# Loads of the feed-forward weight tiles issued by GpSimd instead of SyncE, in an eight-core attention and gated feed-forward layer

**Profile.** The page is one execution under the profiler, slowest core; times in us unless marked ns, Lnnn a source line. Parts: engine busy times, 40 slices in busy tenths (PEclk is TensorE's granted clock), DMA queues, the critical chain, the costliest instruction groups (busy, mean ns, idle before and its releaser), DMA issues.

```text
span 7004.5 us, 79619 instructions; the slowest of 8 cores (6947.6 to 7004.5 us)
## 1 busy us (share of the span) xinstructions
PE 5684.0 (81%) x30072; PEld 2853.5 (41%) x30072; DVE 1361.3 (19%) x2330; ACT 1686.8 (24%) x3084; POOL 21.5 (0%) x43
## 2 busy tenths in 40 slices
PE   0158888888788775999998499999999995999998
PEld 0122233233233233766766233333333333766765
DVE  0321121022012014112111311222111214112111
ACT  0413323322322301111111333333343311111111
POOL 0000000000000000000000000000000000000000
PEclk9678888888878787999999799999999997999999
DMA  9631011011101122667666300000000022667666
GB/s 108 208 99 32 23 29 28 26 29 25 40 15 28 36 74 53 155 148 165 154 151 150 114 10 14 16 14 14 11 10 15 6 65 55 154 148 164 154 151 149
DMA packets 1512223, 531.83 MB, mean 76 GB/s; under 512 B 1449766, under 2 KB 1466406, under 8 KB 1511468
## 3 DMA queue, kind: packets, MB, share of 16 engines
q1 hardware_dynamic: 1396540, 421.86, 26.1%
q0 software_dynamic: 8176, 35.65, 3.3%
q10 hardware_dynamic: 107136, 69.22, 3.2%
HBM read 476.29 MB, written 88.08 MB: 81 GB/s over the span
## 4 chain that ended last, share of the span: by engine, by line
PE 73%; DMA 12%; DVE 4%; ACT 4%; issue 3%; SPq 3%; another core or an unknown queue 1%; ACTq 0%; DVEq 0%; POOLq 0%
PE pb L819 15%; PE pb L584 10%; PE pb L1076 10%; PE pb L1064 9%; PE pb L772 8%; PE pb L1140 6%; PE pb L662 5%; DMA pool_b<-scr_wblk 5%; PE pb L943 5%; SPq L105 3%; PE pb L711 2%; DMA pool_f<-x 2%; DMA scr_wblk<-pool_b 1%; DMA pool_b<-scr_wraw 1%; PE pb L781 1%
## 5 line engine op out<-in xcount | busy, mean ns | idle before, releaser
L819 PE MATMUL pb<-pool_f 128*65 128x512 f32 (+3 forms) x2560 | 1139.4, 574 | 0.0
L796 ACT ACTIVATE pool_f<-pb,tiny 128x512 f32<-128x512 f32 (+3 forms) x1280 | 755.5, 621 | 1373.0 <-PE pb L781 927.7
L1064 PE MATMUL pb<-arena_a,pool_b 128*128 128x256 bf16 x6144 | 736.3, 273 | 171.6 <-DMA pool_b<-scr_wblk 171.1
L584 PE MATMUL pb<-arena_a,pool_b 128*128 128x512 bf16 x3072 | 714.5, 392 | 154.4 <-DMA pool_b<-scr_whilo 154.4
L1140 PE MATMUL pb<-pool_b 128*128 128x512 bf16 x3072 | 693.0, 382 | 106.1 <-DMA pool_b<-scr_wblk 104.9
L1076 PE MATMUL pb<-arena_a,pool_b 128*128 128x256 bf16 x6144 | 734.7, 273 | 16.6 <-ACT pool_f L1153 16.6
L1064 PEld LDWEIGHTS pb<-arena_a,pool_b 128*128 128x128 bf16 x6144 | 600.6, 98 | 251.5 <-issue 180.0
L772 PE MATMUL pb<-pool_b 64*128 64x512 bf16 (+3 forms) x3840 | 697.2, 382 | 0.2 <-ACT pool_f L796 0.2
L1076 PEld LDWEIGHTS pb<-arena_a,pool_b 128*128 128x128 bf16 x6144 | 600.0, 98 | 91.3 <-issue 20.3
L819 PEld LDWEIGHTS pb<-pool_f 128*65 128x65 f32 x2560 | 324.1, 147 | 512.5 <-issue 492.1
L584 PEld LDWEIGHTS pb<-arena_a,pool_b 128*128 128x128 bf16 x3072 | 299.3, 100 | 558.1 <-issue 240.2
(11 more groups left out here) (84 smaller groups left out, 2719.5 us busy)
## 6 DMA issues: line engine op xcount, KB each, us to landing
pool_b<-scr_wblk SPq DMA_DIRECT2D x1152, 256.0 KB, 3.4
pool_f<-x SPq DMA_DIRECT2D x96, 512.0 KB, 4.4
pool_b<-scr_whilo SPq DMA_DIRECT2D x96, 256.0 KB, 4.5
pool_b<-scr_wraw SPq DMA_DIRECT2D x72, 256.0 KB, 2.6
scr_wblk<-pool_b ACTq DMA_DIRECT2D x72, 256.0 KB, 2.6
scr_whilo<-pool_b ACTq DMA_DIRECT2D x64, 256.0 KB, 3.2
scr_o<-pool_b ACTq DMA_DIRECT2D x128, 128.0 KB, 1.7
pool_b<-scr_o SPq DMA_DIRECT2D x64, 256.0 KB, 3.7
```

The lines of the kernel that those rows point to most:

```text
L584: e.matmul(o, l, r, start=st, stop=sp)),
L796: e.activation(d, s_, AF.Exp, bias=bc)),
L819: e.matmul(o, l, r, start=st, stop=sp)),
L1064: e.matmul(o, l, r, start=st, stop=sp)),
```

**Timings so far.**

- time before, median of 2 runs: 7702.97 us (7580.3 to 7825.64)
- the profiled execution's own time: 7006.08 us
- its span, slowest core (core 5): 7004.5 us
- spans of the 8 cores: 6947.6 to 7004.5 us
- mean granted TensorE clock, the cores: 0.894 to 0.910
- busy: TensorE, ScalarE, VectorE, GpSimd: 81%, 24%, 19%, 0%
- the 72 tile loads are issued: 413.6 to 2478.9 us

**Computes.**

```python
def reference(x, ...):                       # x (16, 2048, 1024) f32
    xn = layernorm(x)
    # attention, 16 heads of 64, causal
    q, k, v = split_heads(xn @ Wq + bq), ...  # Wq, Wk, Wv, Wo (1024, 1024)
    att = softmax(where(causal, q @ k.T / 8, -inf))
    s = layernorm((att @ v) @ Wo + bo) * gamma + beta
    # feed-forward, weights int32 in [-127, 127], hidden size 3072
    gate = xn @ (w_gate / 127).T              # w_gate, w_up (3072, 1024)
    up = xn @ (w_up / 127).T
    ffn = (silu(gate) * up) @ (w_down / 127).T   # w_down (1024, 3072)
    return x + s * silu(ffn)
```

**Patch.** The three semaphores of the tile loads are listed under GpSimd, and both kinds of tile load are issued on GpSimd's queue; their waits, addresses and sizes stay.

```diff
-    ld_wt = w.dsem("ld_wt", "sync", 3)
+    ld_wt = w.dsem("ld_wt", "gpsimd", 3)
...
         if kind == "gu":
             _, wi, hc, sl = u
-            tok = w.dma("sync", wtl[sl][:, :],
+            tok = w.dma("gpsimd", wtl[sl][:, :],
                         A(scr_wraw, wi * HID * D + hc * 128 * D,
                           [[D, 128], [1, D]]),
                         waits=[wblk_state["wtl_cons"][sl],
...
             _, oc, g, sl = u
-            tok = w.dma("sync", wtl[sl][:, :],
+            tok = w.dma("gpsimd", wtl[sl][:, :],
                         A(scr_wraw, 2 * HID * D + oc * 128 * HID + g * 1024,
                           [[HID, 128], [1, 1024]]),
                         waits=[wblk_state["wtl_cons"][sl],
```

**Forecast.** The prediction took TensorE to bound the kernel (busy 81% of the span). 38 waits at 1.4 us more each added about 53 us (0.7%), for a forecast of 7755 us, range 7620 to 7870.

**Effect.** Change in run time: +0.62%.

| | before | after |
|---|---|---|
| median of all runs | 7448.14 us (6984.08 to 7882.25, 19 runs) | 7216.77 us (7013.68 to 7751.61, 20 runs) |
| ratio of undisturbed runs | | 1.0062, 95% interval 1.0034 to 1.009 |
| profiled execution, own time | 7006.08 us | 7023.55 us |
| spans of the 8 cores | 6947.6 to 7004.5 us | 6986.7 to 7022.0 us |
| TensorE's wait for the tile loads, the cores | 244.9 to 249.0 us | 272.1 to 275.3 us |

In 10 of the 20 runs of the kernel after, one die or both were granted a lower TensorE clock (0.78 to 0.87 instead of about 0.90), and by their times 14 of the 19 runs of the kernel before were like that, so the two medians do not show the change, and the ratio compares the other runs alone (called undisturbed here). The change makes the kernel slower by 0.6%: 43 us of the 6984 us of an undisturbed run, 24 to 63 us by the interval.

A forecast was written before the change was run, and what follows sets the result against it.

The forecast's parts named there:

- The path: Weight-tile transposes: a pair's second load waits for the first's store; TensorE pays 38 times, 247.0 us; no link removed.
- What SyncE's freed queue gives back: Next head group's weight loads no longer stand behind tile loads; TensorE waited for them only at stage start, so nothing.
- The price of one load: Tile load on GpSimd's queue instead of SyncE's: 0.4 us more to start, at most 1.0 us more to land.
- The sum: TensorE's 38 waits for tile loads, 1.4 us more each: about 53 us, 0.7%.
- The range: Whole kernel: 7620 to 7870 us around 7755, set more by earlier runs' spread (7580.3 to 7825.64) than the sum.
- The way to slower: GpSimd's descriptors held up beside busy VectorE: 4 us longer per load, 152 us, giving 7855 us; over 2% slower: 0.13.

**Why the prediction was right in its mechanism and wrong in its numbers.**

**Main cause.** TensorE waits 38 times for a tile load whose own start waits for the store of the unit before, and each of these waits got longer, because a load on GpSimd's queue starts 0.46 us later (0.52 us after the store's landing, not 0.06) and then takes 0.26 us longer to land (2.90 us, not 2.64). TensorE's wait for these loads rose from 244.9-249.0 us to 272.1-275.3 us on the cores. With only these loads moved to GpSimd (and the second load of the first pair, 39 in all), the kernel had the same wait (270.4 to 273.9 us) and took 1.0053 times as long as the kernel before (1.003 to 1.0075); with only the 33 others moved, the wait was 245.3 to 252.2 us.

**The path.** The prediction held that TensorE pays for the second load of each pair, that the first is hidden, and that the change takes away no link of the chain. The mechanism held: there are 38 waits before and after, and the two parts of the change, measured apart, put the cost on the loads that are waited for. One detail did not: only 31 of the 38 are second loads of a pair. The other seven are the last seven loads of the stage, where the first load of a pair is waited for too.

**What SyncE's freed queue gives back.** The prediction put it at nothing, since TensorE waits for the projection weights only at the start of the stage. The trace after has that one wait, 145.6 us, in which the projection weights are first split into their two halves, and no other. The freed queue does not make the loads dearer either: with only those 39 loads moved, SyncE's queue still waited 1952.8 us for the stores (1992.3 us before, none with all loads moved), and the cost was there in full.

**The price of one load: the term that was mis-sized.** The prediction took 1.4 us: 0.4 us for the start and at most 1.0 us for the landing, from 512 KB loads of x on SyncE's queue (4.2 us) and of a weight on GpSimd's (5.2 us). The start measured 0.46 us; the 0.50 us row that the prediction used leaves out 0.04 us of semaphore and wait ahead of it. The landing was nearly four times too large: for the 256 KB tile the queues differ by 0.26 us. The two rows compared were different transfers at different moments, and half of the size wanted. The sum, 53 us, became 25 us of wait and 29 us of stage, the rest being about 3 us of busy time.

**The whole against the stage.** The forecast of 53 us lies in the measured 24 to 63 us (ratio 1.0062, 1.0034 to 1.009), and so do the 29 us that the stage explains. The rest of the kernel is 4509.3 us before and 4514.3 us after on the median core, while single cores scatter from 4490.2 to 4529.6 us, so whether a few microseconds more are lost behind the stage stays open. That the sum lies near the measured 43 us is therefore partly luck: its landing term was 28 us too large (38 times 0.74 us), and 14 us of the 43 lie outside what the stage explains.

**The range.** 7755 us with 7620 to 7870 stood on a median of two runs, 7702.97 us. Twenty runs after the change had a median of 7216.77 us, 538 us below the forecast and below the range. The step that failed here is the base and not the sum: 7580.3 and 7825.64 us were both far above the profiled execution of the same kernel, 7006.08 us, which stood in the table beside them. Of nineteen runs before the change the lowest was 6984.08 us and the median 7448.14 us. The same sum on the profiled execution would have given 7059 us; single runs after the change took 7013.68 to 7751.61 us, and a range for their median had to allow for all of that.

**The way to slower.** The prediction priced descriptors made by GpSimd being held up beside a busy VectorE at 4 us a load, a size that came from no row. Nothing of it is seen: the 72 issues took 536 to 541 ns each on the slowest core, and VectorE was busy for 1361.3 us before and 1361.6 us after. The Trainium skill, page "DMA: Bandwidth & Descriptors", section "SWDGE vs HWDGE vs iDMA", says that GpSimd writes its descriptor rings to SBUF state from which VectorE can lock it out in a two-port mode. No row here shows such a lock; the issues that ran in this stage were not lengthened.

**What to carry to other kernels.**

A queue is paid for only where somebody waits for its transfers: find the loads whose landing ends a wait, multiply that count by the difference of the queues, measured on transfers of that size, and leave the hidden ones out. When such a load is late because it waits for a store, take that wait away before choosing a queue: here a store semaphore for each slot took 221 us from the stage, where the choice of queue moved 29 us, and it left about 4 us of the stage to that choice. When executions of one kernel lie 10% apart, build the absolute forecast from all of them, the profiled one too.

**What the runs showed of the hardware that was not expected.**

A wait of TensorE costs more than its length. In the kernel before, eight transposes and the next six score matmuls, first after no long wait and then after one of 6.39 us (timeline of TensorE on the slowest core: start, us, what, idle before):

```profile
509.11 0.61 PE L326 MATMUL pbt<-idb_s,pool_b 128*128 128x128 bf16 x8 [0.94 <-DVE pool_b L331]
509.65 0.83 PE L772 MATMUL pb<-pool_b 64*128 64x512 bf16 x6
...
546.43 1.01 PE L326 MATMUL pbt<-idb_s,pool_b 128*128 128x128 bf16 x8 [6.39 <-DMA pool_b<-scr_wraw]
547.38 1.47 PE L772 MATMUL pb<-pool_b 64*128 64x512 bf16 x6
```

The same work takes 2.48 us instead of 1.44 us, the pieces added. The stretches of the same core (us, busy time of TensorE, its weight loads, VectorE, ScalarE and GpSimd, granted clock, DMA share, GB/s) say why:

```profile
530.00:539.40 9.40, 9.40 (x45) 3.72 (x43) 0.00 (x0) 3.53 (x7) 0.00 (x0) 1.00 0.00 0
...
546.00:549.00 3.00, 2.41 (x14) 1.07 (x14) 0.69 (x1) 0.20 (x1) 0.00 (x0) 0.50 0.00 0
549.00:562.00 13.00, 10.82 (x22) 2.67 (x23) 2.06 (x3) 6.92 (x12) 0.00 (x0) 0.54 0.23 61
562.00:578.00 16.00, 16.00 (x62) 4.21 (x61) 0.00 (x0) 7.71 (x13) 0.00 (x0) 1.00 0.00 1
```

Before the wait the granted clock is at 1.00; behind it, it is at 0.50, the lower of its two levels (1.2 GHz), and in the last stretch, with TensorE at work again since 546 us, it is back at 1.00. Over the whole stage this can be read from two kernels with their loads on SyncE's queue, on core 1. The kernel before, then the one with a store semaphore for each slot:

```profile
416.00:2460.00 2044.00, 1661.61 (x6736) 604.88 (x6736) 346.49 (x608) 581.93 (x992) 0.00 (x0) 0.84 0.11 28
```

```profile
405.00:2240.00 1835.00, 1623.44 (x6736) 588.22 (x6736) 347.15 (x608) 580.99 (x992) 0.00 (x0) 0.89 0.13 32
```

The same 6736 matmuls take 38 us less at a granted clock of 0.89 instead of 0.84. The wait for loads is down by 239 us, and other waits are up by 58 us (34 us for VectorE's copy of a transposed tile, 15 and 10 us for ScalarE at line 711). Together that is a stage shorter by 219 us; it measured 2043.3 and 1824.1 us on this core, 219 us. The change studied here made the waits 0.7 us longer but not more of them, and TensorE's busy time in the stage grew by only about 3 us (medians of the eight cores, 1661.9 us before and 1665.2 us after). The Trainium skill, page "TensorE: Matmul & The Clock Gate", section "Part 1: The HAM clock gate", has the clock fall to 1.2 GHz behind idle time; this trace agrees, with 0.50 granted behind a wait of 6.39 us.
